# Pairwise dot products of 2,048 batches: one batch to a partition, four column tiles in TensorE, one store of 128 rows a group

**Trace summary.** How to read it: one execution, slowest core, us unless ns; L and a number is a source line. 1 busy time by engine, 2 the same in 40 slices (tenths; PEclk the granted TensorE clock), 3 DMA queues, 4 the chain that set the end, 5 groups by cost and what they waited for, 6 DMA issues and landing times.

```text
span 231.6 us, 14918 instructions
## 1 busy us (share of the span) xinstructions
PE 210.1 (91%) x6154; PEld 199.6 (86%) x6154; DVE 159.0 (69%) x179; ACT 171.4 (74%) x236; POOL 173.1 (75%) x499
## 2 busy tenths in 40 slices
PE   6677899999999999999999999999999999999700
PEld 5676899999999999999999999999999999999700
DVE  0127477788786767677787767676778767666992
ACT  0563379696978877796969787787959597777882
POOL 1000077898979797989979797979889796979980
PEclk9999999999999999999999999999999999999975
DMA  6999689999999999999999999999999999998075
GB/s 173 405 413 377 205 285 348 361 378 390 391 417 413 415 413 413 414 407 416 413 408 397 416 409 413 409 416 413 411 373 375 418 389 415 366 404 231 6 200 156
DMA packets 22878, 83.80 MB, mean 362 GB/s; under 512 B 3152, under 2 KB 3856, under 8 KB 22864
## 3 DMA queue, kind: packets, MB, share of 16 engines
q1 hardware_dynamic: 19184, 69.06, 76.9%
q0 software_dynamic: 3584, 14.45, 17.6%
q10 hardware_dynamic: 96, 0.13, 0.2%
HBM read 67.11 MB, written 16.52 MB: 361 GB/s over the span
## 4 chain that ended last, share of the span: by engine, by line
PE 82%; DMA 8%; ACT 4%; issue 3%; SPq 1%; ACTq 0%
PE gram_ps L222 52%; PE xt_ps L204 31%; DMA x_sb<-x 8%; ACT lower L139 3%; ACT upper L139 1%; ACT xt_sb L260 0%; SPq L178 0%; SPq L174 0%; SPq L173 0%; ACTq L132 0%; SPq L177 0%; ACTq L269 0%; ACTq L257 0%
## 5 line engine op out<-in xcount | busy, mean ns | idle before, releaser
L260 ACT COPY xt_sb<-xt_ps 128x1024 f32<-128x1024 f32 x128 | 123.5, 1016 | 48.4 <-issue 36.3
L222 PE MATMUL gram_ps<-xt_sb 128*64 128x64 f32 x4096 | 134.9, 224 | 3.5 <-issue 3.5
L222 PEld LDWEIGHTS gram_ps<-xt_sb 128*64 128x64 f32 x4096 | 125.7, 138 | 8.1 <-issue 3.8
L308 DVE COPY gram_sb<-gram_ps 128x512 f32<-128x512 f32 x128 | 82.0, 676 | 61.8 <-PE gram_ps L222 61.8
L139 POOL COPY upper<-square 128x216 f32<-128x216 f32 (+7 forms) x197 | 91.5, 464 | 30.0 <-DVE square L318 28.7
L204 PE MATMUL xt_ps<-ident,x_sb 64*128 64x64 f32 x2048 | 80.9, 228 | 3.9 <-DMA x_sb<-x 3.7
L204 PEld LDWEIGHTS xt_ps<-ident,x_sb 64*128 64x128 f32 x2048 | 71.7, 141 | 9.6 <-issue 5.1
L318 DVE STREAM_TRANSPOSE square<-gram_sb 128x2048 f32<-128x2048 f32 x32 | 74.0, 2311 | 5.0 <-ACT upper L139 2.3
L139 POOL COPY lower<-square 128x124 f32<-128x124 f32 (+3 forms) x240 | 69.7, 290 | 3.7
L139 ACT COPY upper<-square 128x252 f32<-128x252 f32 (+4 forms) x75 | 44.0, 587 | 1.1
L120 POOL DMA_DIRECT2D out<-upper x28 | 15.0, 540 | 18.2 <-ACT upper L139 18.2
(11 more groups left out here) (3 smaller groups left out, 0.3 us busy)
## 6 DMA issues: line engine op xcount, KB each, us to landing
x_sb<-x SPq DMA_DIRECT2D x127, 512.0 KB, 8.9
out<-upper POOLq DMA_DIRECT2D x28, 380.0 KB, 6.1
out<-lower POOLq DMA_DIRECT2D x28, 124.0 KB, 7.3
out<-upper SPq DMA_DIRECT2D x2, 380.0 KB, 3.9
out<-upper SPq DMA_DIRECT2D x4, 190.0 KB, 2.6
x_sb<-x SPq DMA_DIRECT2D x2, 256.0 KB, 3.0
out<-lower SPq DMA_DIRECT2D x2, 124.0 KB, 3.7
out<-lower SPq DMA_DIRECT2D x2, 62.0 KB, 2.0
```

The costliest lines, as they stand in the source:

```text
L222: last = nc.tensor.matmul(gram_ps[h * F:(h + 1) * F, k % GS, :, m], xb, xb, start=True, stop=True)
L260: nc.scalar.copy(dst, xt_ps[:, b:b + 2, :, :].rearrange("d h t c -> d h c t")).then_inc(moved, 2)
L308: nc.vector.tensor_copy(gram_sb[:, g % 2, :, m:m + PAIRS], gram_ps[:, k % GS, :, :]).then_inc(evicted, 1)
```

**Timings so far.**

| | before |
|---|---|
| time, median of 3 runs | 233.78 us (232.93 to 234.13) |
| profiled execution | 233.38 us, span 231.6 us |
| granted TensorE clock, mean | 0.982 |
| PE busy / PE weight loads | 210.1 us (91%) / 199.6 us (86%) |
| ScalarE busy | 171.4 us (74%) |
| GpSimd busy | 173.1 us (75%) |
| VectorE busy | 159.0 us (69%) |
| DMA | 83.80 MB, mean 362 GB/s |
| chain that ended last | PE 82%, DMA 8%, ACT 4%, issue 3% |

**Task.**

```python
r_x = 0.00021031 + 1.00007 * jax.random.normal(..., (2048, 64, 128), jnp.float32)
...
_IU, _JU = np.triu_indices(64, k=1)
gram = jnp.einsum('bfd,bgd->bfg', x, x)
return gram[:, _IU, _JU]
```

**Change tried.** A group is 128 batches (eight units) instead of 64, and a unit takes four runs of four batches, 32 batches apart, so that the four column tiles of TensorE get one batch each and every partition ends up with one whole batch. A batch's square is formed in two matmuls with a stationary of 128 x 32: its upper 32 rows against all 64 columns, its lower 32 rows against the last 32 columns only. ScalarE copies each half unit by itself (512 elements instead of 1,024) and no longer packs, except at the end. VectorE copies 384 elements a partition instead of 512 and turns 3,072 instead of 2,048, half as often. GpSimd packs all 33 pieces of a group and issues one store of 128 rows of 8,064 bytes. In the last group GpSimd packs the lower half, VectorE the first 17 rows, ScalarE the other 15. The first load is no longer split in two, and the warm-up is three matmuls of 512 columns for five of 128.

```diff
+    Q = P // BLK
...
+    M = UB // Q
+    GU = BLK // M
+    UNITS = B // UB
+    GROUPS = UNITS // GU
...
+    J = F + HF
...
+    WARM, N = 3, 512
...
-    x_units = x.rearrange("(u b) (g t) d -> u (b g) (t d)", b=UB, t=FPP)
-    out_stores = out.rearrange("(s g b h) n -> s h b g n", g=SG, b=BLK, h=2)
+    MIXED = [piece for pair in zip(UPPER, LOWER) for piece in pair] + UPPER[len(LOWER):]
+    NP = len(MIXED)
+    CUT = 17
+    UP_A = rows_of(0, 0, CUT - 1) + [(0, CUT - 1, 1)]
+    UP_B = rows_of(0, CUT, HF - 1) + [(0, HF - 1, 1)]
+    def place(half, i):
+        return sum(F - 1 - r for r in range(half * HF + i))
+    x_units = x.rearrange("(s q u m) (g t) d -> s u (m g) q (t d)", q=Q, u=GU, m=M, t=FPP)
+    out_groups = out.rearrange("(s p) n -> s p n", p=P)
...
+        def store(eng, done, n, half0, i0, end):
+            c = slice(place(half0, i0), end)
+            eng.dma_start(out_groups[n, :, c], rows[:, n % QS, c]).then_inc(done, 16)
+        def pack(eng, copy, done, before, s, pieces):
             for n, (half, i, count) in enumerate(pieces):
-                if only is not None and n not in only:
-                    continue
-                rows, j0 = ((upper, 0), (lower, HF))[half]
                 same = [m for m in range(n) if pieces[m][0] == half]
                 if same:
                     eng.wait_ge(done, before + same[-1] + 1)
...
+                width = F - 1 - half * HF - i
+                start = s * SQ + (half * F + i + 1) * HF + i
+                src = bass.AP(square[:, :, :].tensor, start, [[QS * SQ, P], [HF + 1, count], [HF, width]])
+                at = place(half, i)
+                dst = rows[:, s, at:at + count * width].rearrange("p (r j) -> p r j", r=count)
                 copy(dst, src).then_inc(done, 1)
...
+            for n in range(GROUPS - 1):
+                pool.wait_ge(swapped, n + 1)
+                if n >= QS:
+                    pool.wait_ge(stored[n % QS], n // QS * 16)
+                pack(pool, nc.gpsimd.tensor_copy, packed, n * NP, n % QS, MIXED)
                 pool.wait_ge(packed, (n + 1) * NP)
...
+                store(pool, stored[n % QS], n, 0, 0, NOUT)
+            n = GROUPS - 1
+            pool.wait_ge(swapped_low, 1)
+            pool.wait_ge(stored[n % QS], n // QS * 16)
+            pack(pool, nc.gpsimd.tensor_copy, packed, n * NP, n % QS, LOWER)
+            pool.wait_ge(packed, n * NP + len(LOWER))
+            store(pool, stored_low, n, 1, 0, NOUT)
...
+                for k in range(GU):
+                    if not (known(turn) and turn * GU + k < XS):
+                        sp.wait_ge(transposed, 2 * (turn * GU + k - XS + 1))
+                    sp.dma_start(x_sb[:, k % XS, :], x_units[turn, k]).then_inc(loaded[k % XS], 16)
...
             def gram_unit(turn, k):
                 pe.wait_ge(moved, TS + 2 * (turn * PBODY + k + 1))
                 pe.wait_ge(evicted, turn * PBODY + k + 1)
...
+                for m in range(M):
+                    for j0, i0 in ((0, 0), (F, HF)):
+                        for q in range(Q):
+                            c = (q * M + m) * F
+                            last = nc.tensor.matmul(products(k)[q * BLK:(q + 1) * BLK, j0:j0 + F - i0, m],
+                                                    xt_sb[:, k % XTS, c + i0:c + i0 + HF],
+                                                    xt_sb[:, k % XTS, c + i0:c + F], start=True, stop=True)
                 last.then_inc(grams, 1)
...
-                nc.tensor.matmul(gram_ps[:, 0, 0:P // PAIRS, :], zeros[:, :], zeros[:, :], start=True, stop=True)
+                nc.tensor.matmul(gram_ps[:, 0, :], zeros[:, 0:P], zeros[:, :], start=True, stop=True)
...
             def body(turn):
...
+                for k in range(XTS):
+                    for half in range(2):
+                        act.wait_ge(transposed, 2 * (turn * XTS + k) + half + 1)
+                        if half == 0 and not (known(turn) and turn == 0):
+                            act.wait_ge(grams, (turn - 1) * XTS + k + 1)
+                        dst = xt_sb[:, k, :].rearrange("d (q h c t) -> d h q c t", q=Q, h=2, t=FPP)
+                        src = xt_ps[:, (2 * k + half) % TS, :, :].rearrange("d t (c q) -> d q c t", q=Q)
+                        nc.scalar.copy(dst[:, half, :, :, :], src).then_inc(moved, 1)
...
+            n = GROUPS - 1
+            act.wait_ge(padded, 1)
             act.wait_ge(swapped, GROUPS)
-            pack(act, nc.scalar.copy, packed_low[1], 0, s, 1, 2, LOWER)
-            act.wait_ge(packed_low[1], len(LOWER))
-            store_half(act, stored_last, t, s, 1, 2, 1)
+            act.wait_ge(stored[n % QS], n // QS * 16)
+            pack(act, nc.scalar.copy, packed_b, 0, n % QS, UP_B)
+            act.wait_ge(packed_b, len(UP_B))
+            store(act, stored_b, n, 0, CUT, N0)
...
+            def evict_group(turn, g):
+                for k in range(GU):
+                    dve.wait_ge(grams, (turn * BG + g) * GU + k + 1)
+                    if k == 0 and not (known(turn) and turn == 0):
+                        dve.wait_ge(swapped, turn * BG + g - 1)
+                    nc.vector.tensor_copy(gram_sb[:, g, :, k * M:(k + 1) * M], products(k)).then_inc(evicted, 1)
                 dve.wait_ge(evicted, GS + (turn * BG + g + 1) * GU)
...
+                if not (known(turn) and turn == 0):
+                    dve.wait_ge(packed, (turn * BG + g - QS + 1) * NP)
+            def swap(g, j0, j1, done):
+                nc.vector.transpose(square[:, g, j0 * HF:j1 * HF].rearrange("p (j i) -> p j i", j=j1 - j0),
+                                    gram_sb[:, g, j0:j1, :]).then_inc(done, 1)
+            def body(turn, groups):
+                for g in groups:
+                    evict_group(turn, g)
+                    swap(g, 0, J, swapped)
+            body(0, range(BG))
+            with dve.Fori(1, TURNS - 1) as turn:
+                body(turn, range(BG))
+            body(TURNS - 1, range(BG - 1))
+            evict_group(TURNS - 1, BG - 1)
+            swap(BG - 1, F, J, swapped_low)
+            swap(BG - 1, 0, F, swapped)
             dve.wait_ge(padded, 1)
             dve.wait_ge(swapped, GROUPS)
-            dve.wait_ge(stored[QS - 1], (TURNS - 1) * 64)
-            pack(dve, nc.vector.tensor_copy, packed_up, 0, QS - 1, SG - 1, SG, UPPER)
+            dve.wait_ge(stored[QS - 1], (GROUPS - 1) // QS * 16)
+            pack(dve, nc.vector.tensor_copy, packed_a, 0, QS - 1, UP_A)
```

More of the change, by code:

```diff
@@ L12, in build @@
     HF = F // 2
+    Q = P // BLK
     FPP = 8
     UB = P * FPP // F
+    M = UB // Q
+    GU = BLK // M
+    UNITS = B // UB
+    GROUPS = UNITS // GU
     HP = P // 2
[L19 to L27, removed]
+    J = F + HF
     XS, TS, XTS, GS, QS = 8, 4, 4, 4, 2
[L30 to L34, removed]
+    BG = QS
+    TURNS = GROUPS // BG
+    PBODY = XS
     STEP = TS // 2
     PTURNS = UNITS // PBODY
[L38 to L41, removed]
+    WARM, N = 3, 512
+    assert GU % XS == GU % XTS == PBODY % XS == PBODY % XTS == PBODY % GS == 2 * PBODY % TS == 0
+    assert PBODY % STEP == GU % GS == 0
+    assert UNITS == PTURNS * PBODY and GROUPS == TURNS * BG
     N0 = sum(F - 1 - i for i in range(HF))
-    N1 = NOUT - N0
-    SQ = HF * F + HF
+    SQ = J * HF + HF
     def rows_of(half, first, end):
@@ L75, in build @@
         xt_sb = sb("xt_sb", [P, XTS, UB * F])
[L76 to L79, removed]
+        gram_sb = sb("gram_sb", [P, 2, J, BLK])
+        square = sb("square", [P, QS, SQ])
+        rows = sb("rows", [P, QS, NOUT])
         ident = sb("ident", [P, P])
-        zeros = sb("zeros", [P, P])
+        zeros = sb("zeros", [P, N])
         xt_ps = ctx.enter_context(nc.psum_tensor("xt_ps", [P, TS, FPP, HP], fp32))
-        gram_ps = ctx.enter_context(nc.psum_tensor("gram_ps", [P, GS, F, PAIRS], fp32))
+        gram_ps = ctx.enter_context(nc.psum_tensor("gram_ps", [P, GS, N], fp32))
         ident_zeroed = sem("ident_zeroed")
@@ L88, in build @@
         padded = sem("padded")
-        loaded_head = sem("loaded_head")
         loaded = [sem(f"loaded{s}") for s in range(XS)]
@@ L94, in build @@
         moved = sem("moved")
+        evicted = sem("evicted")
         grams = sem("grams")
-        evicted = sem("evicted")
         swapped = sem("swapped")
+        swapped_low = sem("swapped_low")
         packed = sem("packed")
-        packed_first = sem("packed_first")
-        packed_up = sem("packed_up")
-        packed_low = [sem(f"packed_low{a}") for a in range(SG)]
+        packed_a = sem("packed_a")
+        packed_b = sem("packed_b")
         stored = [sem(f"stored{s}") for s in range(QS)]
-        stored_last = sem("stored_last")
+        stored_low = sem("stored_low")
+        stored_a = sem("stored_a")
+        stored_b = sem("stored_b")
         block = ctx.enter_context(nc.Block())
@@ L109, in known, with products @@
             return isinstance(turn, int)
[L111 to L123, removed]
+        def products(k):
```

(101 more changed lines are left out.)

**After the run.**

| | before | after |
|---|---|---|
| time, median | 233.81 us (232.93 to 234.13) | 245.94 us (244.54 to 246.72) |
| span of the profiled execution | 231.6 us | 242.7 us |
| PE busy | 210.1 us (91%) | 199.0 us (82%) |
| ScalarE / GpSimd / VectorE busy | 171.4 / 173.1 / 159.0 us | 136.2 / 128.9 / 124.0 us |
| chain that ended last | PE 82%, DMA 8% | DMA 44%, PE 41%, issue 8% |

The account below looks back on a forecast made before the run. The prediction took TensorE to set the pace, with the DMA queues as full and the bound afterwards. Savings of 1, 1.2 and 1 us and a 0.5 us loss took 233.8 to 231.1 us; it predicted 230.5, range 225 to 258.

Parts of the forecast that it names:

- the Gram step: TensorE's products: 64 instructions a unit instead of 32, claimed at 14 to 15 ns each against 31.6 before.
- break-even: TensorE's products: the time per instruction at which doubling them changes nothing, 1.01 us / 64 = 15.8 ns.
- the DMA queues are as full: Steady stretch: queues at 412 GB/s, share 1.03, with TensorE busy 40.00 of 40 us; DMA becomes the bound.
- The 1 us that was to be won there: Whole run: about 1 us gained from TensorE being slightly faster, with DMA then the bound.
- GpSimd stays off the path: GpSimd's packing: 33 pieces at about 0.29 us, 9.6 us a group, under the 12.7 us in which eight units pass.
- the end would be shorter by 2.2 us: After the last products: 1.2 us less from a 3.5 us transpose and 3.2 us of VectorE packing, 1 us from stores.
- The 1 us that was hoped for from one store instead of two: End of the kernel: a single last store in place of two saves perhaps another 1 us.
- the sum: Whole kernel: 233.8 - 1 (pace) - 1.2 (last transpose and packing) - 1 (store) + 0.5 (unsplit first load) = 231.1 us.
- The strongest way to the other side: TensorE's products: fixed instruction cost prevents tile overlap; about 19 ns each, 0.2 us more a unit, 260 us; slower 0.38.

**Why the prediction was wrong.**

The main cause of the 12 us is TensorE's waiting for its own program. The change doubles the Gram instructions, a unit's code grows from 96 to 160 matmuls and weight loads, and new code stops TensorE at the start, before the loop has been passed through once, and at the end, in the code behind it: six of the ten code packets were followed by a pause, 2.2 to 2.6 us after they began, against two of six before. With the two matmuls of a batch put in one of 96 columns (as many streamed columns, half of the instructions, lower products wrong) the changed kernel took 228.79 us instead of 245.94, 2% less than the kernel before (ratio 0.9817, interval 0.9770 to 0.9865). With every executed instruction kept and only the loop body halved, in a version with four load buffers, the time fell from 284.53 to 275.89 us and the code packets from ten to five.

- That the Gram step (the products of two units) would be slightly cheaper, 14 to 15 ns an instruction: right, and a little better. It measured 12.8 ns against a break-even of 15.8.
- That the DMA queues are as full, so that they become the bound and a cheaper Gram step wins little: right. In the stretch from 80 to 120 us TensorE fell from 40.00 to 35.77 us busy, at 412 GB/s as before. This is also why the loss of the start is not made up: TensorE catches up only on what was loaded meanwhile, and then goes at the pace of the loads. The 1 us that was to be won there was not: from the 14th unit (of 16 batches) to the last transposes 186.5 us passed instead of 183.2.
- That GpSimd stays off the path: right. Its 33 pieces took 7.64 us, forecast as 9.6, in a group of eight units, and 98 units were loaded in the 160 us from 40 to 200 us, 13.1 us for eight.
- That the end would be shorter by 2.2 us: right in kind, 1.3 us from the last product to the end. The transposes took 3.44 us (3.5 forecast), VectorE's packing 2.65 (3.2). The 1 us that was hoped for from one store instead of two did not come: from the issue of the last store to the end 4.2 us passed before (from 227.38) and 4.5 after (from 238.16).
- The step that failed is the sum: it had a term for what each doubled instruction costs to execute and none for what its code costs to arrive. The trace of before showed the term: pauses of 1.52 and 1.96 us of "issue" (TensorE waits for nothing that the profile shows) in the first 24 us, in the middle of runs of products. With 160 for 96 matmuls and weight loads a unit in the same written-out loop they became 2.35, 2.72 and 2.55 us, and the 14th unit was transposed at 38.90 us instead of 32.38, 6.5 us of the loss. In the code behind the loop pauses of 0.90 and 1.96 us came anew.
- The strongest way to the other side was named wrongly too: "a fixed cost for each instruction keeps the four tiles from overlapping". They do overlap; the steady Gram step took about 1.6 us for two units with 64 instructions and 1.64 with 128. The measured time lies within the range of 225 to 258 us, but by luck: the range reached so far up for this mechanism, which did not occur.

A second part of the loss at the start is the clock. TensorE was granted 1.00 from 8 to 12 us; in the next 4 us, with the first pause, it was busy for 1.65 us; from 16 to 24 us it was granted 0.50, its lower level of 1.2 GHz (stretch and its length, then busy us of PE, PEld, DVE, ACT, POOL; clock, DMA share, GB/s):

```profile
12.00:16.00 4.00, 1.65 (x82) 1.44 (x80) 1.10 (x2) 0.18 (x1) 0.00 (x0) 0.98 1.02 414
16.00:20.00 4.00, 2.11 (x67) 1.86 (x64) 0.02 (x1) 2.05 (x4) 0.00 (x0) 0.50 1.03 412
20.00:24.00 4.00, 3.17 (x107) 3.10 (x108) 1.11 (x2) 0.18 (x1) 0.00 (x0) 0.50 0.41 162
```

The Gram step that began at 24.50 us took 2.29 us where a steady one takes 1.72. An estimate of both parts: the pauses up to the 14th unit are 8.6 us (2.35, 2.72, 2.55, 0.62 and 0.31) against 3.5 before, 5.1 us more. The five groups from 15.34 to 26.79 us took 1.66 + 1.18 + 1.83 + 1.97 + 2.29 = 8.93 us; by rows at a clock of 1.00, from the run with at most three loads under way at the start, they take 1.22 + 0.72 + 1.19 + 1.22 + 1.71 = 6.06 us, so that the low clock cost about 2.9 us there. Together that is more than 6.5 us; the cheaper Gram steps take off some of it. No run separated the two; the kernel with half of the Gram instructions also fell to 0.50, from 16 to 20 us, after its one long pause.

On such pauses the Trainium skill ("Runtime: NRT & Kernel Launch", Instruction fetch mechanics) says that TensorE's instructions are refilled in blocks of 16 KiB, 256 instructions, by a DMA queue of the sequencer's own, and that the cost of crossing a block is mostly hidden. The trace agrees on the size: 10 packets for 0.16 MB, and 125 matmuls with as many weight loads between the first two pauses. It does not agree that the cost is hidden: 2.35, 2.72 and 2.55 us stood open.

What stays open: 3.3 us were lost between the 14th unit and the last transposes. 0.90 us of it is a pause in the code behind the loop; the rest, in a stretch that the DMA paces, was not traced to a cause. From 120 to 180 us the queues moved 396, 386 and 385 GB/s in steps of 20 us, against 407, 413 and 390 before. Loading each unit in one run of 512 KB did not give it back (245.60 us). With half of the Gram instructions, and the loads and stores of the changed kernel, the same stretch took 182.2 us (30.75 to 212.92), which suggests that this loss, too, hangs on the instructions; how is not shown.

**What to carry to other kernels.**

Count the instructions of the busiest engine as code, not only as work: when a change makes more and smaller instructions in a written-out loop, look in the trace of before for idle time put down to "issue" early in the span, and price the first pass and the code behind the loop by it. Where the steady stretch is already bound by DMA, a cheaper engine cannot earn such a loss back. Keep the loop body as short as the buffers allow (halving it took 8.6 us off here, in the version with four buffers), and take one wide matmul instead of two narrow ones with the same stationary where the layout permits it.

**What the runs showed of the hardware.**

The code of one loop stayed and that of a longer one did not. The loop over eight units with 160 matmuls and weight loads each (1,280) stayed: one transfer of TensorE's code between 40 and 200 us. The loop over 16 units with 96 each (1,536, waits not counted) did not: it was transferred anew in the third, fifth and seventh pass, nine packets each time and 39 in all, 0.64 MB, with pauses of up to 7.2 us, and the kernel took 57 us more. Where between the two the border lies was not measured.

In the changed kernel a code packet of 16 KB took 0.9 to 1.3 us, and where TensorE stood still for it, it went on 2.2 to 2.6 us after the packet had begun, with eight loads of 512 KB under way (2.4 to 2.6 us at the start) as with three (2.3 to 2.5).

Four column tiles streamed almost twice as fast as two. With four, 48 columns on average took 12.8 ns, 0.27 ns a column; with 96 columns, 1.64 us for 64 instructions give 0.27 again; with two tiles and 64 columns it was 31.6 ns, 0.49 a column. The Trainium skill ("TensorE: Matmul & The Clock Gate", Back-to-back issue gap) gives an issue floor of about 25 ns for a matmul of up to 64 columns; the trace does not agree for column tiles, where one began every 12.8 ns.

Four load buffers of 512 KB instead of eight cost 284.53 us against 245.94: with half of the bytes under way the mean rate fell from 345 to 302 GB/s.
